# Mixture of experts: results kept in expert order and gathered per token

**Trace summary.** One profiled execution on the slowest core, in us unless ns is written; L12 is line 12 of the kernel. 1 busy time (PEld: TensorE's weight loads), 2 busy tenths in 40 slices (PEclk: granted clock), 3 DMA queues, 4 the chain that ended last, 5 costly groups with the idle time before them and its releaser, 6 DMA issues.

```text
span 724.8 us, 12182 instructions
## 1 busy us (share of the span) xinstructions
PE 521.8 (72%) x3784; PEld 318.8 (44%) x3784; DVE 376.0 (52%) x856; ACT 282.1 (39%) x499; POOL 281.6 (39%) x380
## 2 busy tenths in 40 slices
PE   3699989989879979888738877547463886666800
PEld 2354544545435434445314335436352675455600
DVE  0546765777374745784626653114622345554346
ACT  2036654665442534554205552114311332233312
POOL 2211564362520655520760304753555353333310
PEclk9999987999785788986658997758886898777855
DMA  6342332524314125122020010211212222332141
GB/s 158 47 89 34 73 81 52 118 33 89 88 38 81 43 49 118 24 35 34 13 67 14 17 45 4 61 53 41 56 54 67 62 51 82 89 85 77 35 130 44
DMA packets 77597, 44.00 MB, mean 61 GB/s; under 512 B 40258, under 2 KB 73031, under 8 KB 76768
## 3 DMA queue, kind: packets, MB, share of 16 engines
q1 hardware_dynamic: 70320, 33.81, 21.4%
q0 software_dynamic: 4608, 8.47, 3.7%
q10 hardware_dynamic: 2608, 0.95, 0.6%
HBM read 26.06 MB, written 17.92 MB: 61 GB/s over the span
## 4 chain that ended last, share of the span: by engine, by line
PE 43%; DVE 16%; issue 13%; DMA 8%; another core or an unknown queue 6%; SPq 6%; POOL 4%; ACT 3%; ACTq 0%; POOLq 0%; DVEq 0%
PE pV L760 10%; PE pX L724 4%; PE pX L685 4%; PE pX L949 3%; DVE mp L1278 2%; DMA xt<-xT 2%; DMA probs<-ys 2%; PE pX L697 2%; PE pX L929 2%; DVE rden L1327 2%; PE pM L779 2%; PE pX L715 2%; PE pX L931 2%; PE pX L930 2%
## 5 line engine op out<-in xcount | busy, mean ns | idle before, releaser
L1278 DVE TENSOR_REDUCE mp<-pX 128x4 f32<-128x1024 f32 (+4 forms) x128 | 149.8, 1184 | 94.6 <-PE pX L689 55.2
L1023 ACT ACTIVATE probs<-pX 128x1024 f32<-128x1024 f32 x152 | 153.4, 1024 | 103.0 <-PE pX L715 72.8
L633 POOL DMA_INDIRECT ys<-vx,dest x80 | 78.0, 975 | 120.8 <-ACT vx L1088 100.6
L760 PE MATMUL pV<-probs,vx 128*32 128x512 f32 (+1 forms) x736 | 96.9, 624 | 2.0 <-ACT probs L1023 1.6
L724 PE MATMUL pX<-q,kx 50*128 50x512 f32 x248 | 69.2, 554 | 16.1 <-DVE mp L1278 10.0
L685 PE MATMUL pX<-kx,q 48*128 48x512 f32 (+4 forms) x256 | 69.0, 539 | 15.1 <-DMA q<-q_scr 9.5
L617 POOL DMA_INDIRECT xs<-xr,slot x64 | 63.2, 988 | 18.8 <-issue 18.8
L1386 DVE TENSOR_TENSOR probs<-probs,pX 128x512 f32<-128x512 f32 x40 | 27.5, 686 | 65.8 <-ACT probs L1080 47.9
L949 PE MATMUL pX<-we,probs 128*128 x320 | 50.6, 310 | 12.6 <-issue 7.2
L929 PE MATMUL pX<-we,qh 128*128 x80 | 41.1, 514 | 18.8 <-issue 15.7
L949 PEld LDWEIGHTS pX<-we,probs 128*128 128x128 f32 x320 | 47.5, 227 | 13.4 <-issue 13.4
(11 more groups left out here) (154 smaller groups left out, 841.0 us busy)
## 6 DMA issues: line engine op xcount, KB each, us to landing
q<-q_scr SPq DMA_DIRECT2D x46, 128.0 KB
xt<-xs SPq DMA_DIRECT2D x80, 65.0 KB
xt<-xT SPq DMA_DIRECT2D x8, 512.0 KB
probs<-ys SPq DMA_DIRECT2D x16, 256.0 KB
q_scr<-qh SPq DMA_DIRECT2D x32, 64.0 KB
q<-stage SPq DMA_DIRECT2D x128, 2.0 KB
xr<-x SPq DMA_DIRECT2D x8, 256.0 KB, 6.3
raw<-wgu SPq DMA_DIRECT2D x4, 512.0 KB, 6.0
```

The lines of the kernel that those rows point to most:

```text
L633: pool.indirect_dma_start(ys[:, :], bass.IndirectOffsetOnAxis(ap=dest[:, k, h:h + 1], axis=0), ysb[:, k % YOUT, h, :], None, bounds_check= ...
L760: mm = pe.matmul(pV[row:row + 32, cols], vx[:, chunk, pr, :], src[:, pr, cols], start=n == 0, stop=True, skip_group_check=True)
L1023: act.activation(dst, src[:], ACT.Exp).then_inc(exp_done, 1)
L1278: dve.tensor_reduce(mp[:, t % 2, 0, :, i, :], src[:, :, 0:2 * n].rearrange("p r (c v k) -> p r v c k", v=NV, k=32), AX.XY, ALU.max).then_i ...
```

**Timings so far.**

- median of three runs: 730.93 us (722.4, 730.93, 1350.85)
- the profiled execution: its time, its span: 726.96 us, 724.8 us
- mean granted clock of TensorE: 0.817 of full speed
- TensorE's products, weight loads: busy: 521.8 us (72%), 318.8 us (44%)
- VectorE, ScalarE, GpSimd: busy: 376.0 us (52%), 282.1 us (39%), 281.6 us (39%)
- chain that ended last: products, VectorE, issue: 43%, 16%, 13%
- the same: transfers, unknown, sync queue, GpSimd, ScalarE: 8%, 6%, 6%, 4%, 3%

**Computes.**

```python
x = layernorm(x + attention(x))
probs = softmax(x @ router)                       # 8 experts
weights, experts = top_k(probs, 2)
w = softmax(weights)                              # of the two
y = sum over the two chosen experts e of
    w_e * ((silu(x @ gating[e]) * (x @ up[e])) @ down[e])   # 128 -> 256 -> 128
x = layernorm(x + y)
```

**Patch.**

**Results.** ScalarE copies a unit's result out of PSUM unscaled, as one copy of 256 columns (`rows_made`), and SyncE writes it with one direct DMA to the unit's own place in `ys`, in slot order, ten units behind its row loads. GpSimd's `rows_back(t)` now works by token tile: two indirect DMAs read the tile's 128 first and 128 second results into a ring of eight tiles (`YIN`). It waits for all units of the sequence, and from the ninth tile on for the sum of the tile eight before. Tiles 0 to 15 come one in each unit from 24 to 39, held to the unit by a wait on TensorE's gate products; tiles 16 to 31 come after the last unit. VectorE applies the weight in the sum (`combined(t)`: two operations of the sum and two of statistics for a tile, and the twelve that are common to four tiles behind every fourth), one tile in each unit from 26 on, the rest after the last unit.

**Rows.** Since neither destination nor weight travels with the row, `xs` has 128 columns, the second copy of the normed rows is gone, and so are `destinations` and two waits of `rows_in`. Weights (`wts`), the two choices (`choice`) and places stay in SBUF for all tiles; the table has 19 operations, of which the last six make the gather's row numbers (`source`), and row loads need only the first 13. They come five a step in steps 28 to 31 for sequence 0, and five a unit in units 13 to 16 for sequence 1. `hidden_out` moves from VectorE to ScalarE, behind silu.

**Router.** For batches 0 and 1 the 21 operations lie in slices of at most three over four steps, two to six a step; ranks and slots follow two steps later than before. Batches 2 and 3 keep their order, but the last three come a little earlier in the step. ScalarE's small exponentials follow (`EXP_AT`).

**Scatters.** `sort_rows` goes one tile a step in steps 20 to 27, two a step in 28 to 31, one a unit in units 2 to 9, two a unit in units 12 to 15. The zeros behind the sorted rows of sequence 0 go out in step 28 instead of 26. `results_out` and `normalised` move by a few units to follow.

The diff at its core (`GATHER` is 4; definitions of removed functions are those shown above):

```diff
-TB_OPS = 18
-CB_OPS = 22
+TB_OPS = 19
+TB_ROWS = 13
+CB_OPS = 28
...
+    if m_ < NT // RT_TILES - 2:
+        RT_AT.update({s_: (m_, (0, 2), (2, 4), (4, 6)), s_ + 1: (m_, (6, 8), (8, 10), (10, 12)),
+                      s_ + 2: (m_, (12, 14), (14, 16), (16, 18)), s_ + 3: (m_, (18, 18), (18, 20), (20, 21))})
+        RANK_AT[s_ + 3] = m_
+        SLOT_AT[s_ + 4] = m_
+    else:
+        RT_AT.update({s_: (m_, (0, 2), (2, 9), (9, 18)), s_ + 1: (m_, (18, 21), (21, 21), (21, 21))})
+        RANK_AT[s_ + 1] = m_
+        SLOT_AT[s_ + 2] = m_
...
-        xr = sb("xr", [P, NT, 2, XW])
+        xr = sb("xr", [P, NT, D])
...
+        def rows_combined(eng, t):
+
+            eng.wait_ge(cb_ops, t // 4 * CB_OPS + 4 * (t % 4) + 2)
...
-                if s == 26:
+                if s == 28:
                     zeros_behind(0)
...
-                    sp.wait_ge(tb_ops, (ph + 1) * TB_OPS)
+                    sp.wait_ge(tb_ops, ph * TB_OPS + TB_ROWS)
                     sp.wait_ge(s_xs[ph], 16 * NT)
...
-                    sp.wait_ge(dest_done, k - XIN + 1)
-                    sp.wait_ge(y_done, k - XIN + 1)
...
+            def rows_made(k):
+                sp.wait_ge(y_done, k + 1)
+                sp.dma_start(ys[k // UNITS].rearrange("(i h p) d -> i p h d", h=2, p=P)[k % UNITS],
+                             ysb[:, k % YOUT]).then_inc(s_ys[k % YOUT], 16)
...
+                if k >= XIN + 4:
+                    rows_made(k - XIN - 4)
...
-                    for k in (1, 0):
-                        op = pool.tensor_scalar(xr[:, 4 * m + i, k, 0:D], tile(4 * m + i), mv[:, m % 2, i, 0:1],
-                                                y[:, i:i + 1], ALU.subtract, ALU.mult)
-                    op.then_inc(x1_done, 1)
+                    pool.tensor_scalar(tile(4 * m + i), tile(4 * m + i), mv[:, m % 2, i, 0:1], y[:, i:i + 1],
+                                       ALU.subtract, ALU.mult).then_inc(x1_done, 1)
...
+            def rows_back(t):
+                b = t // TPS
+                if t % TPS == 0:
+                    pool.wait_ge(tb_ops, (b + 1) * TB_OPS)
+                    rows_done(pool, b)
+                if t >= YIN:
+                    rows_combined(pool, t - YIN)
+                for k in range(2):
+                    pool.indirect_dma_start(yin[:, t % YIN, k, :], None, ys[b][:, :],
+                                            bass.IndirectOffsetOnAxis(ap=source[:, t, k:k + 1], axis=0),
+                                            bounds_check=SLOTS * P - 1, oob_is_err=False).then_inc(s_yin[t % YIN], 16)
...
-                for m in range(NT // RT_TILES - 1):
-                    j = s - (8 * m + 17)
-                    if 0 <= j < 4:
-                        sort_batch(m, 2 * j, 2 * j + 2)
+                if 20 <= s < 28:
+                    sort_rows(s - 20)
+                if 28 <= s < 32:
+                    sort_rows(2 * s - 48)
+                    sort_rows(2 * s - 47)
...
-                    sort_batch(NT // RT_TILES - 1, 2 * j, 2 * j + 2)
-                if k >= 2:
-                    rows_back(k - 2)
-            rows_back(NU - 2)
-            rows_back(NU - 1)
+                if 2 <= k < 10:
+                    sort_rows(14 + k)
+                if 12 <= k < 16:
+                    sort_rows(2 * k)
+                    sort_rows(2 * k + 1)
+                if 0 <= k - UNITS - GATHER < TPS:
+                    pool.wait_ge(g_psum, k)
+                    rows_back(k - UNITS - GATHER)
+            for t in range(TPS, NT):
+                rows_back(t)
...
+            def hidden_out(k):
+                act.wait_ge(hT_psum, k + 1)
+                wait(act, d_psum, k - 1)
+                act.copy(hidT[:, k % 2, :], pV[:]).then_inc(hT_done, 1)
+
+            def rows_made(k):
                 act.wait_ge(d_psum, k + 1)
                 if k >= YOUT:
-                    act.wait_ge(s_ys[k % YOUT], 32 * (k // YOUT))
-                for h in range(2):
-                    op = act.activation(ysb[:, k % YOUT, h, :], pX[2][:, 1, h * D:(h + 1) * D], ACT.Copy,
-                                        scale=xin[:, k % XIN, h, D + 1:D + 2])
-                op.then_inc(y_done, 1)
+                    act.wait_ge(s_ys[k % YOUT], 16 * (k // YOUT))
+                act.copy(ysb[:, k % YOUT].rearrange("p h d -> p (h d)"), pX[2][:, 1, 0:2 * D]).then_inc(y_done, 1)
...
+                for j in range(4):
+                    if s == 28 + j:
+                        for n in range(5 * j, min(5 * j + 5, TB_OPS)):
+                            table_op(0, n)
...
+                for n in range(*ops[0]):
+                    rt_op(m, n)
                 largest_score(a, 2)
...
+                    if part < 2:
+                        op = dve.scalar_tensor_tensor(tile(t), yin[:, t % YIN, part, :], wts[:, t, part:part + 1], tile(t),
+                                                      ALU.mult, ALU.add)
+                    elif part == 2:
+                        op = dve.bn_stats(st6[:, i, :], tile(t))
+                    else:
+                        op = dve.bn_aggr(mv[:, c % 2, i, :], st6[:, i, :])
...
+            def combined(t):
+                for n in range(4 * (t % 4), 4 * (t % 4) + 4):
+                    combine_op(t // 4, n)
+                if t % 4 == 3:
+                    for n in range(16, CB_OPS):
+                        combine_op(t // 4, n)
...
+                for j in range(4):
+                    if k == 13 + j:
+                        for n in range(5 * j, min(5 * j + 5, TB_OPS)):
+                            table_op(1, n)
+                if 0 <= k - UNITS - GATHER - 2 < TPS:
+                    combined(k - UNITS - GATHER - 2)
+            for t in range(NU - UNITS - GATHER - 2, NT):
+                combined(t)
```

More of the change, by code:

```diff
@@ L165, in lg_group @@
     return m if (s - 10) % 4 == 0 and 0 <= m < NGR else None
[L168 to L182, removed]
+RT_AT, RANK_AT, SLOT_AT = {}, {}, {}
+for m_ in range(NT // RT_TILES):
+    s_ = 8 * m_ + 15
+    if m_ < NT // RT_TILES - 2:
[7 more added lines that the diff above has]
+        SLOT_AT[s_ + 2] = m_
+EXP_AT = {s_: (e[0], 0) for s_, e in RT_AT.items() if e[1][0] == 0}
+EXP_AT.update({s_: (e[0], 1) for s_, e in RT_AT.items() if any(a_ <= 18 < b_ for a_, b_ in e[1:])})
 def projected(s):
@@ L381, in rows_done @@
             for j in range(YOUT):
-                wait(eng, s_ys[j], 32 * len(range(j, last, YOUT)))
+                wait(eng, s_ys[j], 16 * len(range(j, last, YOUT)))
+        def rows_combined(eng, t):
+            eng.wait_ge(cb_ops, t // 4 * CB_OPS + 4 * (t % 4) + 2)
         def write_queries(eng, n, j):
@@ L1186, in slot_op @@
             def slot_op(m, n):
-                pos, part, one1, one2 = (rt[:, i] for i in (0, 1, 5, 6))
+                pos, part = (rt[:, i] for i in (6, 7))
+                one1, one2 = (choice[:, m * RT_TILES:(m + 1) * RT_TILES, k, :] for k in range(2))
+                spot = place[:, m * RT_TILES:(m + 1) * RT_TILES]
                 ph = m // 2
@@ L1212, in table_op @@
                 wide = tb[:]
-                ex, row, end, lim = (ti[:, i, :] for i in range(4))
+                moved = tb[:, 0:2 * TPS, :]
+                ex, row, by = (ti[:, i, :] for i in range(3))
                 last = run[:, ph, :]
+                tiles = slice(ph * TPS, (ph + 1) * TPS)
                 def along(v, n):
@@ L1319, in step @@
                                       ALU.mult, ALU.add).then_inc(ln_seed, 1)
-                if m is not None and half == 0:
-                    for n in range(0, 2):
-                        rt_op(m, n)
+                for n in range(*ops[0]):
+                    rt_op(m, n)
                 largest_score(a, 2)
@@ L1330, in step @@
                     dve.tensor_tensor(attT[:], pV[:, 0:P], rden[:], ALU.mult).then_inc(att_done, 1)
-                if m is not None and half == 1:
-                    for n in range(18, RT_OPS):
-                        rt_op(m, n)
                 largest_score(a, 3)
@@ L1342, in step @@
                     dve.tensor_tensor(tile(t), pM[:, 256:384], tile(t), ALU.add).then_inc(z_done, 1)
-                if m is not None and half == 0:
-                    for n in range(2, 9):
-                        rt_op(m, n)
+                for n in range(*ops[1]):
+                    rt_op(m, n)
                 if 0 <= t < NT:
@@ L1350, in step @@
                     dve.bn_stats(st6[:, t % 4, :], tile(t)).then_inc(st_done, 1)
-                if m is not None and half == 0:
-                    for n in range(9, 18):
-                        rt_op(m, n)
+                for n in range(*ops[2]):
+                    rt_op(m, n)
             dve.wait_ge(q_split, 1)
```

224 lines of the change are left out of this document (81 added, 143 removed).

**After the run.** Faster: a run takes 8.1% less time than it did.

The changed kernel takes 673.74 us (median of ten runs, 663.4 to 679.78) against 731.97 for the kernel before on the same chip: ratio 0.919, 95% interval 0.912 to 0.926. Forecast were 679, range 645 to 722. The profiled execution took 674.21 us, close to the median, with a span of 672.4: 52.4 less than the earlier trace rows, where the sum said 47.7; the medians lie 58.2 apart.

A forecast was written before the change was run, and what follows sets the result against it. No engine fills the span; the wait that ends last bounds each stretch. Gains 18.8 + 12 - 5 + 5 + 13 + 5 + 23.9 - 25 = 47.7 off 724.8, plus 2.2, gave 679 us, range 645 to 722.

The forecast's parts named there:

- router in slices: Steps around the first two router batches: slicing VectorE's small operations gains 18.8 us of 28.8 excess, bounds 8 to 29.
- scatters in attention, first unit: Steps 20 to 31: shorter scatter runs gain 12 us; the first unit, waiting for the last run, loses 5.
- units 0 to 17: Expert phase: 5 and 8 us from result scatters gone between row scatters, 5 from spreading the table; bounds 3 and 26.
- units 18 to 25 (forecast for 18 to 23): Units 18 to 23, left without any indirect DMA: 0.86 us less each, 5 gained.
- units 26 to 38: Thirteen units with one tile gathered and summed each: 4.4 us a unit, 23.9 gained, bounds 0 and 31.
- tail: After the last unit: 32 gathers of sequence 1 start only then; 25 us lost, 8 of them for stalls.
- The run of twelve: Last unbroken run of row scatters in attention, ending only when attention ends: priced at 13 us.
- The three places of the forecast: Expert phase: 460 to 480 us returns 5, 523 to 564 returns 8, the table's unit returns 5.
- One of the signs of being wrong: Expert phase, later units: units taking over 5 us beside gathers would show the forecast wrong.
- Stalls don't shrink with the runs: Rival on scatters and later units: cut-up runs cost as much per scatter; 711 us, 719 with a worse tail; chance 0.17.
- Slower: Rival: indirect DMAs hold ScalarE and VectorE whatever they carry, tail ring works in two rounds; 750 us, chance 0.10.
- Lighter: Rival: VectorE hides the slices, the tail's gathers are harmless, later units take 3.87 us; 659 us, chance 0.15.

The follow-up runs named there:

- no_scatter: Changed kernel without the row scatters of attention steps 20 to 31, sequence 0's sorted rows being zeros written early; 656.32 us, ratio 0.911 to the kernel before.
- unsliced: Changed kernel with the router's operations of batches 0 and 1, and their ranks and slots, put back as before; 693.64 us, ratio 0.960.
- no_gather: Changed kernel without the gathers of sequence 0, its sums reading what the ring holds; 669.63 us, ratio 0.912.
- four: Changed kernel with VectorE adding four tiles in a block every fourth unit, gathers still one a unit; 690.06 us, ratio 0.941.
- tail_pause: Changed kernel with one GpSimd pause after sixteen of the last 32 gathers; 669.55 us, ratio 0.921, tail 64.6 us against 69.9.
- pace_units: Changed kernel with GpSimd waiting for each unit's gate products before that unit's row scatters in the expert part; 659.88 us, ratio 0.917.

**Why the prediction was right, and where it was not.**

| term | forecast | measured |
|---|---|---|
| router in slices | 18.8 | 22.4 (8.2 and 14.2) |
| scatters in attention, first unit | 12 - 5 | -5.4 |
| the rest of attention | 0 | 3.7 |
| units 0 to 17 | 5 + 8 + 5 | 27.0 |
| units 18 to 25 (forecast for 18 to 23) | 5 | 6.2 |
| units 26 to 38 | 23.9 | 23.8 |
| tail | -25 | -25.4 |
| sum | 47.7 | 52.4 |

**The sum held because misses cancel, and that is luck.** The step that failed is the scatters of attention: 12 were to be gained, 5.4 were lost. 21.1 come back in their old places, 26.5 go in the last five steps. The run of twelve was priced well (13; no_scatter shows 14). What was left out is that the same step moves batch 1's slots and the table into these steps, and that such a burst is paid twice, in the stand and in the half clock behind it. The prediction has all 77 small operations "at most six at a time", but the slots of a batch stay one block of eight, and even five of the table's together come with a stand of 1.60 us. I counted slots and table by their durations, with the router's, and priced no clock. The 5 us put at the first unit didn't come either: it starts 3.3 us behind the last reciprocal, before and after. Against this miss of 12.4 stand 9.0 in units 0 to 17, 3.6 of the router and 3.7 of the rest of attention. Half of VectorE's 20.8, 10, on the path was too cheap for the operations left whole. For the sliced ones the rows don't give a clean price: some 5 of the 22.4 are batch 0's slots, which moved from tiles 14 to 16 into tiles 17 to 20 (29.8 in unsliced, 34.6 in the changed kernel).

**Units 0 to 17** gained 9 more than forecast and 1 more than its bound. The three places of the forecast measured 4.6 (units 0 to 5, against 5), 10.1 (12 to 17, against 8) and 7.5 (the table's unit 11, against 5). The other 4.8 is in units 6 to 10, where result scatters were taken out and I counted nothing; no run isolates them.

**Units 26 to 38: the right number from wrong parts.** I took 3.87, the rate beside a pair of indirects, and a third of the sums. By no_gather the pairs cost nothing that shows, and 7 to 9 us are the nine gathers that catch up; by four, 11 to 16 of the gain are the block of a four-tile sum cut up. Other profiles of the same code would have given as little as 18.5. One of the signs of being wrong came, units over 5 beside gathers: 27 and 28 took 7.0 and 6.8. The clock did rise, from 0.77 to 0.94, as put.

**The tail** came term by term: write 3.1 (2.4 forecast), gathers 41.5 (41.0), and 13.4 from the last gather's end to the last norm against 12.8 by the sum's terms with the 8 of stalls. The ring never filled; the stalls took the form of slow dispatch, and tail_pause shows that they hang on the run's length. The 32 gathers start 1.31 apart on average, the 0.975 and 0.30 of the forecast within 0.03: the sums beside them, up to 0.40 us each, held none of them for their length.

**The rivals.** "Stalls don't shrink with the runs" falls by pace_units. "Slower" would have needed the ring in two rounds, which didn't come. "Lighter" was wrong on the tail and had the units at 3.87, where they took 4.41.

**What to carry to other kernels.**

Price a burst on one engine by the stand that it makes on TensorE, and look in the windows for the half clock behind it: cutting up the router's operations was worth some 20 us of attention here, cutting up the sums 11 to 16. An order in a queue does not pace it: GpSimd sent what was laid out as pairs and fours in runs of twelve and sixteen, and a wait on the unit's own progress got 15 us back in units 0 to 17 of two profiles. When a sum comes out right, check its terms: here a miss of 12 us stood against one of 9. And look at how far the same code differs from profile to profile before reading a few microseconds of a stage.

**What was not expected of the hardware.**

Some 24 us into an unbroken run of gathers VectorE's small operations, 0.16 to 0.35 us long, start up to 2.1 us apart, with no releaser but each other or none in the trace; one pause of 3 us after sixteen gathers removes it. What holds them there was not found. And a stand of TensorE of 2.12 us was followed by 9 us at the clock's lower level while it was busy throughout.
